# Cross-attention and feed-forward layer: other work beside the scores of the last batch

### Which function is being tuned?

```python
x = x + xattn(layernorm(x), ctx, mask)      # q, k, v projections, softmax over 1024, Wo
h = gelu(layernorm(x) @ sign(w1).T * alpha1 + b1)
x = x + (h @ sign(w2).T) * alpha2 + b2
```

### Which lines change?

Of the last batch's loop: one up projection of batch 6 is multiplied there in place of three, and the first half of the first output projection of batch 7 (the channels of attnT's first tile) is multiplied there. The order of scores and value steps at the loop's end is another. VectorE makes both the high and the low part of the split rows. In the tail, the up projections 1 to 6, the halves of the two output projections and up 7 follow one another in a new order, and the last two down steps of batch 7 run by halves of the tokens.

```diff
-RAW = 3
+RAW = 1
@@ down_last
-            def down_last(p, m, to):
+            def down_last(p, m, to, toks=range(ST)):
                 pe.wait_ge(h_split, HC * p + m + 1)
-                for tok in range(ST):
+                for tok in toks:
...
-                last.then_inc(f_ready if m == HC - 1 else h_used, 1)
+                if toks[-1] == ST - 1:
+                    last.then_inc(f_ready if m == HC - 1 else h_used, 1)
@@ TensorE, end of the last batch's loop
                     scores(n, 54, 57, last)
+                    values(n, 25)
                     pe.wait_ge(acc_taken, NG * n + 3)
-                    up(p, 1, bank[0])
-                    values(n, 25)
+                    pe.wait_ge(attn_ready, 4 * n + 2)
+                    project_o(0, bank[0], 0, 2)
                     scores(n, 57, 60, last)
                     values(n, 26)
+                    scores(n, 60, 62, last)
                     values(n, 27)
-
-                    scores(n, 60, 62, last)
-                    pe.wait_ge(raw_taken, 2)
-                    up(p, 2, bank[0])
+                    scores(n, 62, 64, last)
                     values(n, 28)
-                    scores(n, 62, 64, last)
                     values(n, 29)
@@ TensorE, tail
-            for m in range(RAW, 7):
+            for m in range(RAW, 6):
                 up(n - 1, m)
             pe.wait_ge(attn_ready, 4 * n + 3)
-            pe.wait_ge(raw_taken, RAW)
-            project_o(0, bank[0])
+            project_o(0, bank[0], 2)
+            up(n - 1, 6)
+            pe.wait_ge(acc_taken, NG * n + 4)
+            project_o(1, bank[1], 0, 2)
+            pe.wait_ge(attn_ready, 4 * n + 4)
+            project_o(1, bank[1], 2)
             up(n - 1, 7)
-            pe.wait_ge(attn_ready, 4 * n + 4)
-            project_o(1, bank[1])
             down_whole(n - 1, before)
...
-            for m in range(HC):
+            for m in range(HC - 2):
                 down_last(n, m, bank)
                 if m + 4 < HC:
                     up(n, m + 4)
+
+            for toks in (range(0, 2), range(2, ST)):
+                for m in range(HC - 2, HC):
+                    down_last(n, m, bank, toks)
@@ ScalarE, last batch
-                    exps(n, 0, 39, last)
-                    split_y(p, 0, bank[1])
-                    exps(n, 39, 45, last)
-                    split_y(p, 1, bank[1])
-                    exps(n, 45, 64, last)
+                    exps(n, 0, 64, last)
@@ VectorE
+            def split_both(b, c, src):
+                dve.wait_ge(ty_ready, 2 * b + c + 1)
+                nc.vector.tensor_copy(xh[:, c, :], src).then_inc(xh_ready, 1)
+                split_y(b, c, src)
...
-                    split_y(p, 0, bank[1])
+                    split_both(p, 0, bank[1])
...
-                    split_y(p, 1, bank[1])
+                    split_both(p, 1, bank[1])
                     take_raw(p, 0, bank[1])
...
-                    take_raw(p, 1, bank[0])
...
-                    take_raw(p, 2, bank[0])
```

More of the change, by code:

```diff
@@ L1258, in iteration @@
                 weigh_even(n, 2)
-                if last:
-                    take_raw(p, 1, bank[0])
                 if not last:
```

### What does the profiler show before the change?

One profiled execution on the slowest core, in us unless ns is written; L12 is line 12 of the kernel. 1 busy time (PEld: TensorE's weight loads), 2 busy tenths in 40 slices (PEclk: granted clock), 3 DMA queues, 4 the chain that ended last, 5 costly groups with the idle time before them and its releaser, 6 DMA issues.

```text
span 745.8 us, 16448 instructions
## 1 busy us (share of the span) xinstructions
PE 730.0 (98%) x6106; PEld 350.5 (47%) x6106; DVE 468.7 (63%) x939; ACT 596.8 (80%) x678; POOL 16.9 (2%) x21
## 2 busy tenths in 40 slices
PE   9899999999999999999999999999999999999995
PEld 6533344383434733356333653337433473333475
DVE  4533585458754787446874578646785468655876
ACT  3498799868998599976999679896898868999953
POOL 0000000000000000000000000000000000000000
PEclk9999999999999999999999999999999999999998
DMA  8995598235971289524793338923598037981001
GB/s 270 160 206 153 134 197 147 90 57 153 196 160 42 56 186 192 117 57 109 147 197 107 53 124 176 153 84 56 147 196 163 3 54 187 171 181 58 1 1 60
DMA packets 42195, 93.23 MB, mean 125 GB/s; under 512 B 10928, under 2 KB 23728, under 8 KB 38832
## 3 DMA queue, kind: packets, MB, share of 16 engines
q1 hardware_dynamic: 42032, 92.52, 56.7%
q10 hardware_dynamic: 128, 0.26, 0.3%
HBM read 38.21 MB, written 4.19 MB: 57 GB/s over the span
## 4 chain that ended last, share of the span: by engine, by line
issue 95%; PE 3%; DVE 1%; POOL 0%; POOLq 0%
PE slot L407 1%; PE bank L438 1%; PE slot L438 1%; POOL rstd L291 0%; DVE ctx_s L969 0%; DVE ctx_s L1126 0%; DVE ctx_s L1137 0%; POOLq L293 0%; PE bank L360 0%; POOLq L291 0%; DVE flag L1330 0%; POOL minus_half L286 0%; DVE small L1328 0%; POOLq L1424 0%
## 5 line engine op out<-in xcount | busy, mean ns | idle before, releaser
L807 ACT ACTIVATE probs<-slot 128x1024 f32<-128x1024 f32 x512 | 483.4, 1029 | 50.3 <-PE slot L383 48.1
L394 PE MATMUL bank<-probs,v_aug 128*32 128x512 f32 x2048 | 254.5, 597 | 0.0
L383 PE MATMUL slot<-q_stack,k_stack 64*128 64x512 f32 x1024 | 178.1, 438 | 5.1 <-ACT probs L807 2.7
L383 PEld LDWEIGHTS slot<-q_stack,k_stack 64*128 64x128 f32 x1024 | 82.6, 184 | 157.8 <-ACT probs L807 129.0
L394 PEld LDWEIGHTS bank<-probs,v_aug 128*32 128x32 f32 x2048 | 55.6, 109 | 97.3 <-issue 75.3
L407 PE MATMUL slot<-x_parts,w_sign 128*128 128x512 f32 x244 | 68.8, 414 | 0.0
L343 PE MATMUL bank<-wv,ctx_s 128*32 128x256 f32 x1024 | 67.6, 383 | 0.0
L818 ACT ACTIVATE hf<-slot,b_s,alpha 128x512 f32<-128x512 f32 x48 | 36.6, 776 | 30.7 <-DVE h_parts L1105 28.3
L418 PEld LDWEIGHTS slot<-w_sign,h_parts 128*128 128x128 f32 x384 | 50.1, 188 | 4.9 <-DVE h_parts L1105 2.2
L418 PE MATMUL slot<-w_sign,h_parts 128*128 128x256 f32 x384 | 52.0, 283 | 0.0
L1055 DVE RECIPROCAL hf<-sums 128x512 f32<-128x512 f32 x15 | 50.3, 3353 | 0.5
(11 more groups left out here) (137 smaller groups left out, 598.7 us busy)
## 6 DMA issues: line engine op xcount, KB each, us to landing
k_stack<-k_split SPq DMA_DIRECT2D x200, 128.0 KB, 4.7
q_stack<-q_split SPq DMA_DIRECT2D x252, 64.0 KB, 2.8
stage<-in_mask SPq DMA_DIRECT2D x16, 512.0 KB, 4.4
xnT<-in_mask SPq DMA_DIRECT2D x16, 512.0 KB, 5.8
ctx_s<-in_ctx_t SPq DMA_DIRECT2D x7, 1024.0 KB, 5.1
k_stack<-k_split SPq DMA_DIRECT2D x112, 64.0 KB, 2.3
xn<-in_x SPq DMA_DIRECT2D x9, 512.0 KB, 3.6
y<-in_x SPq DMA_DIRECT2D x7, 512.0 KB, 4.7
```

The lines of the kernel that those rows point to most:

```text
L383: done = nc.tensor.matmul(slot_of(e, last)[:, a * S:(a + 1) * S], k_stack[ROWS * a:ROWS * (a + 1), p, kc * P:(kc + 1) * P], q_stack[ROWS * ...
L394: last = nc.tensor.matmul(bank[g % 2][32 * h:32 * h + 32, :], v_aug[:, kc, g % 2, (g // 2) * GH + h, :], probs[:, e % 8, (h % 2) * S:(h % ...
L807: nc.scalar.activation(probs[:, e % 8, :], slot_of(e, last)[:], ACT.Exp, scale=SCALE).then_inc(exp_done, 1)
```

### What were the times without the change?

| | before |
|---|---|
| time, median of 3 runs | 747.92 us (746.61 to 748.45) |
| profiled execution: time, span | 747.57 us, 745.8 us |
| TensorE busy, whole span | 730.0 us (98%) |
| ScalarE busy, whole span | 596.8 us (80%) |
| VectorE busy, whole span | 468.7 us (63%) |
| 655 to 690 us: ScalarE, VectorE busy | 33.07, 17.14 us |
| 690 to 700 us: TensorE, ScalarE, VectorE busy | 10.00, 9.00, 9.52 us |
| 715 to 735 us: TensorE busy | 19.88 us |

### Did it help?

Change in run time: -0.2%.

| | before | changed |
|---|---|---|
| median of 20 executions each | 746.64 us | 745.00 us |
| lowest, highest | 745.94, 750.53 us | 744.33, 747.17 us |
| profiled execution: time, span | 747.57, 745.8 us | 747.17, 745.4 us |

The ratio is 0.998, with a 95% interval of 0.9972 to 0.9989: the change makes the kernel 0.11 to 0.28% faster, 0.8 to 2.1 us, by the medians 1.64 us. That is near the difference that was forecast (1.7 us). The time itself, 745.00 us, lies 0.2 us under the forecast range, which was counted down from the 747.92 us of the first three executions; 20 executions have their median 1.28 us lower. The two profiled spans differ by 0.4 us only, and the trace shows why.

A forecast was written before the change was run, and what follows sets the result against it. ScalarE was taken to bound the last batch's loop up to about 688 us, then TensorE, also in the tail. Loop 1.8 - tail 0.2 + split 0.1 = 1.7 us earlier: 746.2 us, range 745.2 to 747.5.

The forecast's parts named there:

- Casts: Last batch's loop, up to about 688 us: ScalarE sets the pace; moving two casts to VectorE frees about 0.9 us.
- Up projections: Last batch's loop after about 688 us: TensorE is last; taking two up projections out frees 2.3 us.
- Half output projection: Last batch's loop: half an output projection put in on TensorE costs some 0.8 to 0.9 us.
- The base: Whole kernel: the time before, 747.92 us from the first three executions, from which the forecast range was counted down.
- Hardly a wait: Half output projection in the loop: TensorE reaches it about when attnT is written, 693.12 us, so hardly waits.
- The new order of scores and value steps: Loop's end: four value steps behind the last scores fill TensorE past the last exponential; loop 1.8 us earlier, not 2.3.
- Tail: After the loop: TensorE-bound, two up projections more, half an output projection less, attnT waits of 0.46 and 0.37 filled: 0.2 later.
- Split of the last two down steps by tokens: Kernel's end: first half of the output starts 0.5 us sooner, second still waits for the last matmul: 0.1 us.
- The way to the other side: Loop: VectorE finishes attnT 1.4 us late, loop gains nothing, tail's added 1.1 us shows: 749.0 us; slower given 0.05.

### Why the time came out below the range, and the difference as forecast

**The main cause of the gain is the last batch's loop, 1.35 us of the 1.57 us that the traces show.** Both are counted from one exponential ahead of all the edits: 1.35 us to the first up projection of the tail (called the loop's end here), 1.57 us to the issue of the last stores. Two parts bring it, by near 0.75 and 1.2 us, and one gives 0.6 us back. Casts: with the two casts alone moved from ScalarE to VectorE the loop ended 0.73 us earlier, and with them alone given back 0.76 us later. Up projections: with the two alone taken out of the loop it ended 1.22 us earlier. Half output projection: with it taken out again the loop ended 0.60 us earlier than in the changed kernel. 0.73 + 1.22 - 0.60 makes 1.35.

**The base failed, and with it the time.** The forecast subtracted 1.7 us from 747.92 us, the median of three executions that lay 1.84 us apart, more than the gain. Over 20 executions the kernel before has its median at 746.64 us; less 1.7 that is 744.94, and 745.00 was measured. The traces show what the seven profiled executions (of the two kernels and five variants) differ by ahead of the change. The thirteenth exponential of the first batch starts at 42.08 us in the kernel before, at 43.02 us in the changed one and at 40.53 us in the earliest of the seven; from there to the start of the exponentials in the last batch's loop where the change begins to act, all seven take 622.86 to 622.94 us. A late start goes through to that point undiminished. The profiled execution of the kernel before (747.57 us), the one trace behind the forecast, began 1.55 us behind the earliest. What the three timed executions did in that stretch no trace shows, so why their median lay 1.28 us high stays open.

**That the difference came out as forecast is in part luck.** Its largest term, the up projections, was 1.1 us too large. What it charged against them was too large as well and made up for it: the half output projection and the new order at the loop's end, 1.35 us together, cost 0.60 together, and the tail came out 0.33 us better than forecast.

**Casts, 0.9 us forecast, 0.75 measured.** The mechanism was right: ScalarE set the pace there. A stretch of 24 exponentials in the loop and the two casts took 23.32 us before, of which ScalarE was busy 23.19; the same exponentials without the casts took 22.80, busy 22.42. So 0.25 us of the freed time turned into short waits, and 0.23 us came back where the wait behind the block fell from 0.40 to 0.17. TensorE was listed busy for 22.16 of the 23.32 us and yet was not what held the stretch, since casts on another engine shortened it. The Trainium skill, page "Perfetto Trace Analysis", section "Identifying the Most-Contended Engine", says that the share in which matmuls are busy is no good measure of how close TensorE is to roofline; this trace agrees.

**Up projections, 2.3 us forecast, 1.22 measured.** This is the term that was mis-sized most. The forecast priced the two by the time that they take on TensorE. Taken out alone they brought what ScalarE had waited for scores around them: 0.40 and 0.85 us before, and no listed wait between the last 13 exponentials after. From then on ScalarE's exponentials set the pace, and the rest of TensorE's freed time bought nothing.

**Half output projection, 0.8 to 0.9 us forecast, 0.60 measured.** "Hardly a wait" on attnT was near right: TensorE waited 0.17 us for it. ScalarE waited 0.52 us for the scores behind the half.

**The new order of scores and value steps, 0.5 us set aside.** The reason was right: with the new order TensorE came to the tail 1.30 to 1.31 us after the last exponential in three kernels, with the old one 1.04 to 1.05 us in four. The size was not: with the old order alone put back the loop ended 0.27 us earlier. Without the half output projection in the loop the order seems to cost nothing, since the casts and the up projections, each done alone in the old order, add up to the 36.31 us to the loop's end that the new order gave. The old order without the half was not run with all the other parts in place.

**Tail, 0.2 us later forecast, 0.13 earlier measured.** The forecast took TensorE as the limit, with VectorE close behind, and charged TensorE's extra up projections, although it said itself that VectorE's chain holds the start of the transposes. What holds the tail is that chain: from its copy of the last accumulated bank to the transposes of the normalised rows it took 14.78 us before and 14.65 after, with one listed wait, 0.30 us for GpSimd, in either. TensorE, with its added work, still waited 0.33 us for these rows, as before. It stands close behind: with the half output projection back in the tail as well, the transposes came 0.48 us after the rows and the tail grew by 0.53 us. The fit also needed the tail's new order: with the two up projections moved there and the old order kept, VectorE waited 0.90 us for the second output projection, and the tail grew by 0.90 us.

**Split of the last two down steps by tokens, 0.1 us forecast, some 0.1 measured**: from the transposes to the last stores 21.36 to 21.42 us in four traces with it, 21.50 to 21.52 in three without.

**The way to the other side** (VectorE late with attnT by 1.4 us) did not come: TensorE waited 0.17 us for attnT.

### What carries over to other kernels?

A gain of two parts in a thousand is smaller than what three executions of this kernel differ by: forecast the difference, and give the time a base as wide as the executions lie apart, or count from an instruction that stands ahead of the change in both traces. Where two engines take turns as the last one in a loop, try each part alone: here the two added up, 0.73 and 1.22 us. Price work that is taken off one engine by the waits that it causes on the other, and not by its own time: two up projections of 2.3 us on TensorE stood beside waits of 1.25 us together on ScalarE, and brought 1.22. Moving work from a tail into a full loop pays only if it stands there without a wait and is taken from what holds the tail: here half an output projection cost 0.60 us in the loop and saved 0.53 us in the tail.

### What did the runs show of the hardware?

Two of the seven profiled executions had TensorE's clock at the lower level for a while in the first batch, as the granted clock of 0.50 from 30 to 32 us shows; from the first exponential to the block at 41 to 43 us they took 13.72 and 13.75 us, five others 12.10 to 12.12. So one such fall cost 1.6 us, as much as the whole change gains. It came after TensorE had waited 2.31 and 1.93 us for the first stacked queries, and did not come after waits of 2.15, 1.73, 1.68, 1.50 and 1.48 us in the others, so the length of that wait alone doesn't decide it. The Trainium skill, page "TensorE: Matmul & The Clock Gate", section "What's actually happening", names the levels 1.2 and 2.4 GHz and calls the clock's warm-up "run-variable". The traces show both levels, 0.50 and 1.00 granted in executions of the same instructions, and what varied in them is whether the clock fell. The rest of the spread among these seven is the start of the first exponential, between 28.41 and 29.98 us, each time behind the stacked queries that a DMA brings.

The mean granted clock of whole executions separates the times as well. Of the changed kernel's 20 executions, the six at 0.994 to 0.996 took 746.25 to 747.17 us, and the 14 at 0.997 and 0.998 took 744.33 to 745.36. With the casts given back to ScalarE, five executions at 0.992 to 0.996 took 747.09 to 749.02 us and seven at 0.997 to 0.999 took 745.39 to 746.23. The separation is less clean in other variants: with the casts alone moved, an execution at 0.999 took 747.13 us.
